# Spreading the next batch's token path over six slots instead of four

**Profiler page.** One profiled execution on the slowest core, in us unless ns is written; L12 is line 12 of the kernel. 1 busy time (PEld: TensorE's weight loads), 2 busy tenths in 40 slices (PEclk: granted clock), 3 DMA queues, 4 the chain that ended last, 5 costly groups with the idle time before them and its releaser, 6 DMA issues.

```text
span 804.6 us, 15155 instructions
## 1 busy us (share of the span) xinstructions
PE 752.3 (94%) x4556; PEld 648.2 (81%) x4556; DVE 661.9 (82%) x2168; ACT 587.4 (73%) x1451; POOL 467.6 (58%) x392
## 2 busy tenths in 40 slices
PE   4889989999999999999998999999999999999998
PEld 3878878878888888878887888877888788887887
DVE  4778999988999998899998999887676878777643
ACT  4258999987999987989887899985437576674232
POOL 0579999999999999999999999940000000000000
PEclk9599999999999999999999999999999999999999
DMA  9821101000000000100000210000000000000000
GB/s 228 257 73 39 24 13 22 14 14 21 21 21 14 21 15 17 24 21 14 19 17 15 65 23 14 21 14 14 1 2 1 0 1 1 2 15 13 27 27 27
DMA packets 20656, 23.97 MB, mean 30 GB/s; under 512 B 6848, under 2 KB 15488, under 8 KB 20192
## 3 DMA queue, kind: packets, MB, share of 16 engines
q1 hardware_dynamic: 19072, 20.85, 10.4%
q0 software_dynamic: 624, 2.12, 0.9%
q10 hardware_dynamic: 880, 0.04, 0.1%
HBM read 11.46 MB, written 2.10 MB: 17 GB/s over the span
## 4 chain that ended last, share of the span: by engine, by line
PE 60%; issue 12%; DVE 12%; ACT 9%; DVEq 0%; ACTq 0%
PE bank L672 12%; PE bank L674 11%; PE bank L673 11%; PE bank L1629 7%; ACT prob L910 5%; PE bank L1646 2%; PE bank L1643 2%; PE bank L1657 2%; PE bank L1659 2%; DVE pt_lo L1251 2%; DVE o_b L1257 2%; ACT prob L890 1%; ACT pt_hi L919 1%; DVE bias_m L1200 1%; PE bank L1592 1%
## 5 line engine op out<-in xcount | busy, mean ns | idle before, releaser
L823 POOL TENSOR_SCALAR hot<-raw_gu,lut 128x352 f32<-128x352 int32 x120 | 178.7, 1489 | 12.2
L829 POOL TENSOR_TENSOR total<-total,hot 128x352 f32<-128x352 f32 (+1 forms) x168 | 159.3, 948 | 14.0
L890 ACT ACTIVATE prob<-bank,bias_m 128x128 f32<-128x128 f32 (+3 forms) x256 | 135.6, 530 | 31.6 <-DVE bias_m L1200 30.6
L1200 DVE CUSTOM_DVE_ANT_0 bank<-bank,mask 128x128 f32<-128x128 f32 (+3 forms) x256 | 125.6, 494 | 20.8 <-issue 19.6
L910 ACT ACTIVATE prob<-prob,rden 128x128 f32<-128x128 f32 (+3 forms) x240 | 122.2, 553 | 6.5 <-DVE rden L1234 5.0
L1251 DVE TENSOR_TENSOR pt_lo<-bank,pt_hi 128x512 fp32r<-128x512 f32 x160 | 109.1, 682 | 12.7 <-ACT pt_hi L919 12.2
L1629 PE MATMUL bank<-ident,prob 128*128 128x128 f32 x640 | 98.8, 277 | 13.2 <-ACT prob L910 9.7
L919 ACT CAST pt_hi<-bank 128x512 fp32r<-128x512 f32 x160 | 94.3, 589 | 13.5 <-PE bank L1629 9.4
L1629 PEld LDWEIGHTS bank<-ident,prob 128*128 128x128 f32 x640 | 72.8, 140 | 30.5 <-ACT prob L910 23.3
L823 POOL TENSOR_SCALAR hot<-raw_dn,lut 128x352 f32<-128x352 int32 (+1 forms) x60 | 87.1, 1451 | 6.1
L672 PE MATMUL bank<-kt_hi,qt_hi 128*128 128x128 f32 (+3 forms) x256 | 86.7, 339 | 1.2 <-ACT prob L890 0.8
(11 more groups left out here) (213 smaller groups left out, 2044.9 us busy)
## 6 DMA issues: line engine op xcount, KB each, us to landing
o_b<-o_a SPq DMA_DIRECT2D x64, 128.0 KB, 2.2
x<-in_L_attn_a_x_dram SPq DMA_DIRECT2D x4, 512.0 KB, 7.7
wo_nat<-in_L_attn_a_wo_dram SPq DMA_DIRECT2D x1, 2048.0 KB, 14.2
out_dram<-x SPq DMA_DIRECT2D x16, 128.0 KB, 1.8
wqu<-in_L_attn_a_wq_up_dram SPq DMA_DIRECT2D x2, 768.0 KB, 8.3
wo_b<-wo_a SPq DMA_DIRECT2D x2, 512.0 KB, 4.3
wqr<-in_L_attn_a_wq_rope_dram SPq DMA_DIRECT2D x4, 192.0 KB, 7.1
raw_dn<-in_L_ffn_down_idx_dram POOLq DMA_DIRECT2D x1, 688.0 KB, 6.6
```

Source lines behind the costliest of these rows:

```text
L823: nc.gpsimd.tensor_scalar((hot if v else total)[:, 0:n], raw[:, c:c + n], float(v), lut[:, v:v + 1], ALU.is_equal, ALU.mult).then_inc(lut_ ...
L829: nc.gpsimd.tensor_tensor(dst, total[:, 0:n], hot[:, 0:n], ALU.add).then_inc(lut_sum, 1)
L890: nc.scalar.activation(prob[:, n % 2, h, 0:w], bank[2 + h % 2][:, 0:w], ACT.Exp, bias=bias_m[:, n % 2, h:h + 1], scale=-1.0, accum_out=den ...
L1200: nc.vector.tensor_tensor_reduce(out=bank[2 + h % 2][:, 0:w], in0=bank[2 + h % 2][:, 0:w], in1=mask[:, TB * P - w:TB * P], scale=1.0, scal ...
```

**Timings so far.**

| what | value |
|---|---|
| time, median of 3 runs (lowest to highest) | 805.18 us (801.78 to 805.82) |
| span of the profiled execution (its own time) | 804.6 us |
| TensorE busy | 752.3 us (94%) |
| VectorE busy | 661.9 us (82%) |
| ScalarE busy | 587.4 us (73%) |
| GpSimd busy | 467.6 us (58%) |
| chain that ended last, by engine | TensorE 60%, issue 12%, VectorE 12%, ScalarE 9% |
| mean granted TensorE clock | 0.985 of full speed |

**Task.**

```python
q_c = _rms_norm(x @ wq_down.T, q_norm_w)            # 192 wide
kv_c = _rms_norm(x @ wkv_down.T, kv_norm_w)         # 64 wide
k_rope_shared = (x @ wk_rope.T).reshape(bs, seq_len, 1, D_ROPE)
...
k_rope_shared = _apply_rope(k_rope_shared, cos, sin)
...
scores = jnp.einsum('bqhd,bkhd->bhqk', q, k) * scale    # 16 heads, causal
probs = jax.nn.softmax(scores.astype(jnp.float32), axis=-1).astype(q.dtype)
out = jnp.einsum('bhqk,bkhd->bqhd', probs, v)
```

**Patch.** VectorE's 20 steps of the token path (12 up to the end of the reciprocal square root, 4 key norms, 4 rope operations) were put five to a slot in slots 8 to 11, at the places 0, 2, 3, 8 and 10 of a slot. They are now put 4, 4, 4, 3, 3 and 2 to a slot in slots 8 to 13. The place numbers count the gaps between the slot's own steps: 0 is behind the first reciprocal of the softmax, 3 behind the second, 8 behind the second row maximum, 10 behind the rope of the queries. The last refinement step moves from place 2 of slot 10 to place 8 of slot 10. The last two rope operations move to slot 13. TensorE's wait for them moves from slot 12, ahead of the first query transpose, to slot 14, ahead of the key transpose. ScalarE's list is untouched.

```diff
-TOKEN_AT = (0, 2, 3, 8, 10)
+TOKEN_AT = ((0, 2, 3, 8), (0, 2, 3, 8), (0, 2, 3, 8), (0, 2, 10), (0, 2, 10), (0, 10))
...
-                    if 8 <= u <= 11 and k in TOKEN_AT:
-                        j = len(TOKEN_AT) * (u - 8) + TOKEN_AT.index(k)
+                    if 8 <= u <= 13 and k in TOKEN_AT[u - 8]:
+                        j = sum(len(at) for at in TOKEN_AT[:u - 8]) + TOKEN_AT[u - 8].index(k)
                         token_step(j if j <= RSQRT else j + TB, m)
...
                     if 12 <= u <= 14:
                         if u == 12:
                             pe.wait_ge(tok_q, TB * m)
+                        if u == 14:
                             pe.wait_ge(tok, token_count(m, 12))
                         to_features(m, u - 12)
```

**Outcome.** Slower: a run takes 1.2% more time than it did.

| | before | changed |
|---|---|---|
| median | 804.38 us (801.78 to 805.82, 4 runs) | 813.72 us (812.79 to 814.11, 4 runs) |
| ratio to before | | 1.012 (95% interval 1.0098 to 1.0142) |
| span of the profiled execution | 804.6 us | 812.1 us |

The kernel became 9.3 us slower; the forecast was 807.0 us and its range ended at 811.0.

What follows compares the result with a forecast made beforehand. The prediction took three engines in turn to hold the slots, VectorE in slot 9, TensorE in slot 12. Its terms, -0.4 - 0.1 + 0.2 + 0.9 = +0.6 us a crossing, +1.8 for three, gave 807.0 us, range 801.5 to 811.0.

Steps and rivals of the forecast that it cites:

- The wait: Slot 10: ScalarE's query scaling starts 1.2 us later, behind the last refinement step moved past the second row maximum.
- How much of it reaches TensorE: Slot 10: three quarters of ScalarE's 1.2 us delay, 0.9 us a crossing, reaches TensorE through the normalising of the probabilities.
- The gain ahead of slot 10: Two refinement steps fewer ahead of slot 10, where VectorE is full, save 0.4 us a crossing.
- the 0.36 us read from the chain: Length of one VectorE refinement step on the chain that ended last; with 0.15 us for a common one, basis of 0.4 us.
- 0.1 net (0.2 less 0.1): Per crossing: 0.2 us lost in slots 12 and 13 taking moved VectorE work, less 0.1 us gained in slot 11.
- The outcome that was named as strongest on the slow side: Whole ScalarE wait arrives (1.4 us), rope operations delay row maxima in slots 12 and 13 by 0.5 us: 810.9 us.

**Why the prediction was wrong.**

The main cause of the 9.3 us is that ScalarE waits for the last refinement step, and TensorE behind it. Three comparisons show it, and they put it at 5 to 8 us. Giving the changed kernel's first query scaling a place at the end of slot 11, where the step has long ended, left VectorE's order as it was and took the kernel from 9.3 us over the kernel before to 3.2 us over it (806.57 beside 803.37): 6.1 us. Putting the changed kernel's last refinement step back ahead of the row maxima gave 808.74 us for 813.72: 5.0 us. Moving the step behind the second row maximum in the kernel before gave 812.64 us against 804.29, 8.3 us, but two key norms moved with it. A crossing, below, is one of the three times that a batch's slots carry the next batch's token path, and a slot is measured from its rope of the queries to the next slot's.

**The wait was foreseen, and its length was right in two crossings of three.** The prediction said that ScalarE would wait 1.2 us in each. It waited 1.35, 1.16 and 2.00 us. In the third the step itself took 0.71 us, where it took 0.15 before, because it met an addition of GpSimd and ended 0.02 us behind it.

**How much of it reaches TensorE was the term that failed.** The prediction let three quarters pass, 0.9 us a crossing. In the second crossing, at full clock, a wait of 1.16 us made slot 10 1.30 us longer; TensorE, which had idled 0.09 us at that place before, idled 1.55. With the step moved alone, waits of 1.27 and 1.16 us made slots 10 to 12 1.39 and 1.37 us longer. So at full clock the whole wait arrived, and something more. In all slot 10 cost 5.3 us over three crossings where 2.7 were forecast, and part of that is the next term.

**The clock was not in the sum.** TensorE's granted clock fell to half for 3.4 us in slots 10 of the first and third crossings, and the matmuls ran at the lower level: the queries' first matmul took 0.63 us where it took 0.39 before. In the third the fall began at 362.31 us, while TensorE stood idle (2.43 us, up to 362.67); in the first at 109.72, half a microsecond after it had taken up work again behind 1.54 us of idle time; in the second, behind 1.55 us, it did not come. What decides between the first two is not shown. The first slot 10 was 2.07 us longer and the second 1.30; less the 0.19 us by which the first wait was longer, that gives about 0.6 us for the fall, an estimate. In the third, 1.9 us longer for a wait of 2.00 us, the two cannot be told apart. The Trainium skill, "TensorE: Matmul & The Clock Gate", section "HAM oscillation — how this bites in real kernels", tells of such a pattern, a wait of the engine and then matmuls on a throttled clock. The third crossing agrees, with 2.43 us of idle time and the 0.63 us; the second, with 1.55 us and no fall, does not show it.

**The gain ahead of slot 10 did not come.** The prediction took 0.4 us a crossing from two steps fewer in slots 8 and 9. The two slots together came out 0.39 us longer, 0.18 shorter and 0.29 longer. The length of a step was misread: one delays the next instruction by about 0.1 us, and the 0.36 us read from the chain was one that began 0.13 us into a GpSimd operation and took 0.44 us in place of 0.15. And where the steps stand decides what else meets GpSimd: in slot 8 of the first crossing the sum that ends the rope of the queries took 1.01 us in place of 0.42, and the slot was 8.12 us long for 7.57. In slot 8 of the third crossing the same happened also in the kernels that left slot 8 alone (7.56 and 7.58 us for 6.99), so that one is no effect of the steps.

**Slots 11 to 13 cost more than was counted.** The prediction balanced about 1 us of moved work in a slot against 1.1 us of free VectorE time, and took 0.1 net (0.2 less 0.1). With the key norm and rope moved alone the kernel took 807.53 us against 804.29, 3.2 us or 1.1 us a crossing (by its interval 0 to 5.4 us in all). Two things are seen. Slot 12 of the changed kernel was 0.51 and 0.49 us longer in the first two crossings, and in each one rope operation of the shared key part met an addition of GpSimd: it took 0.91 us for 0.43 before in the first, and another took 1.04 for 0.28 in the second. In the third none took over 0.41 us, and slot 12 was as long as before. And free time that lies behind a wait for TensorE's scores is not free for operations that stand in front of the next softmax step: before, VectorE waited 0.60 us in slot 12 of the third crossing ahead of its first row maximum; with the keys late that idle time is gone, and ScalarE waits for row maxima, 0.31 us in slot 12 and 0.69 us in slot 13 (0.22 us before).

**The outcome that was named as strongest on the slow side, 810.9 us, had the right mechanism,** the wait and the rope operations together, and was still 2.8 us short, by the clock and by the lengthening in the next batches' first slots, 1.8 us, which is told below.

**What to carry to other kernels.**

When a producer's step is moved within a slot, look up who reads its result in every other engine's list, and when, and do so in every crossing. In the third crossing of the kernel before, from which the forecast was made, the scaling began 0.04 us after the step had ended; in the first two it began 0.58 us after, so there the first half microsecond of delay was free. What went beyond became a stall of three engines in a ring: VectorE late, ScalarE waiting for it, TensorE behind ScalarE. Order the remedies by cost: moving the waiting instruction behind what others need (here to the end of the next slot) kept the spreading and took away two thirds of the loss. No kernel with the spreading was faster than the kernel before, 806.57 us against 803.37 at best. Low average use of the waiting engine is no sign of slack: ScalarE was busy 73% of the time, and in the crossing at full clock its whole wait arrived. A forecast should pass such a wait on whole, with a lower clock as an extra.

**What the hardware showed that was not expected.**

The 1.8 us lost in the first two slots of batches 1 and 2 come from a place that the change does not touch. The sum of two SBUF operands that ends the rope of the queries is stretched or not according to where it meets GpSimd. With the keys moved alone (VectorE, then GpSimd, from the timeline of one stretch):

```profile
170.47 1.08 DVE L1219 TENSOR_TENSOR q_tok<-q_tok,q_rot 128x256 f32<-128x256 f32 x1
...
179.77 0.42 DVE L1219 TENSOR_TENSOR q_tok<-q_tok,q_rot 128x256 f32<-128x256 f32 x1
```
```profile
170.34 0.94 POOL L829 TENSOR_TENSOR total<-total,hot 128x352 f32<-128x352 f32 x1
...
179.27 1.46 POOL L823 TENSOR_SCALAR hot<-raw_gu,lut 128x352 f32<-128x352 int32 x1
```

The first began 0.13 us into GpSimd's addition and ended 0.27 us behind it; the second ran within GpSimd's one-input operation and took its usual 0.42. In the kernel before, 20 of these sums began during a GpSimd addition. 16 of them took 0.61 to 1.20 us, and each time the time already run of the addition and the length of the sum make 1.22 to 1.23 us; the other four began 0.86 us or more into the addition and took the usual 0.42. Of 38 that began during the one-input operation 36 took 0.5 us or less; the other two, begun 0.13 and 0.26 us into it, took 0.70 and 0.57 us and both ended 0.83 us after its start. So against that operation there is a block too, and a short one. The Trainium skill, "SBUF — State Buffer", section "Who interferes with whom", states that a VectorE instruction with two SBUF inputs contends with a GpSimd instruction that reads SBUF, and that the order of issue decides who blocks. The trace agrees for GpSimd's addition, and for its one-input operation, which reads SBUF too, in these two of 38.

The refinement step that ScalarE waited for is an instruction of the same kind. In the third crossing of the changed kernel its 0.71 us stand in this addition:

```profile
360.03 0.93 POOL L829 TENSOR_TENSOR total<-total,hot 128x352 f32<-128x352 f32 x1
```

It began 0.24 us into the addition and ended 0.02 us behind it, and so it was with all ten refinement steps that began during an addition after 66 us of that kernel: they ended 0.02 to 0.03 us behind it, however long that made them (0.17 to 0.89 us).

In this kernel such meetings repeat: the two slots became 9.56 and 9.30 us long for 9.21 and 8.83 in batch 1, and 9.61 and 9.33 for 9.15 and 8.84 in batch 2, with sums of 1.03 to 1.11 us in place of 0.42 to 0.43. With both scalings at the end of slot 11 they were 9.24 and 8.85, and 9.14 and 8.85, with sums of 0.42 to 0.62. With the step moved alone the second of them was 9.06 us in batch 1 with a sum of 0.84, and 8.92 in batch 2 with one of 0.70: the slot's length goes with the length of the sum. So the shift in time that a change brings can cost as much as its own waits; this was read from the traces, and no run moved GpSimd's work by itself. How the 3 us that remain without ScalarE's wait divide between fuller slots 11 to 13 and such meetings stays open; the growth of slot 12 goes with the meetings.
